# Inverse roots seeded by ScalarE's logarithm and exponential, and row statistics split between VectorE and ScalarE

**Trace summary.** One profiled execution on the slowest core, in us unless ns is written; L12 is line 12 of the kernel. 1 busy time (PEld: TensorE's weight loads), 2 busy tenths in 40 slices (PEclk: granted clock), 3 DMA queues, 4 the chain that ended last, 5 costly groups with the idle time before them and its releaser, 6 DMA issues.

```text
span 1261.4 us, 29339 instructions
## 1 busy us (share of the span) xinstructions
PE 1059.1 (84%) x10925; PEld 787.2 (62%) x10925; DVE 806.9 (64%) x1955; ACT 580.3 (46%) x937; POOL 266.1 (21%) x309
## 2 busy tenths in 40 slices
PE   4799999999988999997988899868439999999930
PEld 2465665656666666665656566545329999999920
DVE  3677787777788887776767676655534444444447
ACT  1366666666655565644436354545212222222214
POOL 1034222232222200002020201120422222222210
PEclk8899999999999999999898988888559999999975
DMA  6005635536440001001010100010147676777654
GB/s 260 27 28 176 197 125 175 172 117 206 141 117 28 11 18 44 10 10 45 10 45 10 46 11 23 16 37 2 58 134 213 209 219 210 217 214 212 203 225 195
DMA packets 94650, 139.27 MB, mean 110 GB/s; under 512 B 11217, under 2 KB 68945, under 8 KB 93105
## 3 DMA queue, kind: packets, MB, share of 16 engines
q1 hardware_dynamic: 87888, 114.98, 29.1%
q0 software_dynamic: 6624, 22.42, 4.6%
HBM read 76.56 MB, written 60.29 MB: 108 GB/s over the span
## 4 chain that ended last, share of the span: by engine, by line
PE 67%; DVE 17%; issue 8%; another core or an unknown queue 3%; ACT 2%; SPq 2%; DMA 2%; DVEq 0%; ACTq 0%; POOLq 0%
PE PS L814 10%; PE PS L825 10%; PE PS L551 9%; PE PS L572 8%; PE PS L521 6%; PE PS L629 4%; DVE part L1108 4%; PE PS L625 4%; PE PS L670 3%; PE PS L643 2%; PE PS L696 2%; PE PS L708 1%; PE PS L803 1%; PE PS L528 1%
## 5 line engine op out<-in xcount | busy, mean ns | idle before, releaser
L1108 DVE TENSOR_REDUCE part<-PS 128x6 f32<-128x768 f32 (+1 forms) x256 | 269.9, 1086 | 92.9 <-PE PS L528 59.8
L891 ACT ACTIVATE pT<-PS 128x768 f32<-128x768 f32 (+1 forms) x256 | 220.8, 915 | 111.8 <-PE PS L551 89.2
L551 PE MATMUL PS<-big 32*128 32x256 f32 (+1 forms) x2048 | 136.4, 380 | 21.0 <-issue 15.7
L572 PE MATMUL PS<-pT,vaug 128*32 128x256 f32 (+1 forms) x2048 | 129.3, 371 | 22.4 <-DVE y L1242 16.1
L1567 POOL TENSOR_SCALAR_AFFINE_SELECT pT<-pT 128x512 f32<-128x512 f32 x128 | 81.6, 638 | 311.4 <-ACT pT L891 307.3
L814 PEld LDWEIGHTS PS<-oT,big 128*128 128x128 f32 x1136 | 140.1, 194 | 5.4 <-ACT oT L1002 1.8
L814 PE MATMUL PS<-oT,big 128*128 128x128 f32 x1136 | 140.8, 278 | 1.0 <-ACT oT L1002 1.0
L551 PEld LDWEIGHTS PS<-big 32*128 32x128 f32 x2048 | 98.3, 189 | 65.0 <-issue 63.2
L825 PE MATMUL PS<-w2s,qkn 128*128 x568 | 134.4, 380 | 0.0
L902 ACT ACTIVATE oT<-PS 128x256 f32<-128x256 f32 x128 | 49.0, 383 | 174.9 <-PE PS L572 148.7
L1002 ACT ACTIVATE oT<-PS 128x256 f32<-128x256 f32 x71 | 27.2, 383 | 189.9 <-PE PS L803 189.9
(11 more groups left out here) (169 smaller groups left out, 1646.5 us busy)
## 6 DMA issues: line engine op xcount, KB each, us to landing
big<-w SPq DMA_DIRECT2D x71, 512.0 KB
xs_dram<-zrow SPq DMA_DIRECT2D x24, 1496.0 KB, 9.3
oT<-xs_dram SPq DMA_DIRECT2D x71, 136.0 KB
xin<-xT SPq DMA_DIRECT2D x16, 256.0 KB, 2.8
w2s<-w POOLq DMA_DIRECT2D x1, 4096.0 KB, 15.3
xb<-x SPq DMA_DIRECT2D x16, 256.0 KB, 11.3
xin<-ctxT SPq DMA_DIRECT2D x16, 256.0 KB, 2.8
big<-p_dram SPq DMA_DIRECT2D x4, 1024.0 KB, 7.9
```

Of the source, the lines that this page charges most:

```text
L551: ins = pe.matmul(o, keys, a[r0:r1, 0, g, q0:T], start=True, stop=True)
L572: ins = pe.matmul(o[PADDED * i:PADDED * (i + 1), q0:T], vaug[:, n % 4, kt, head(g, i), :], pT[:, k % 2, i, kt * T:kt * T + T - q0], start= ...
L891: act.activation(pT[:, k % 2, 2 * half:2 * half + 2, 0:wide], src, ACT.Exp).then_inc((exp_a, exp_b)[half], 1)
L1108: dve.tensor_reduce(dst, src, AX.X, ALU.max, negate=True).then_inc((max_a, max_b)[half], 1)
```

**Timings so far.**

| | before |
|---|---|
| time, median of 3 | 1257.66 us |
| time of the profiled execution | 1263.13 us |
| its span | 1261.4 us |
| TensorE busy, share of the span | 1059.1 us, 84% |
| VectorE busy | 806.9 us, 64% |
| ScalarE busy | 580.3 us, 46% |
| GpSimd busy | 266.1 us, 21% |
| 30 to 390 us, mostly self-attention: TensorE, VectorE, ScalarE busy | 328.0, 272.2, 223.1 us |
| 390 to 700 us, cross-attention: the same | 278.8, 228.7, 165.2 us |
| 1213 to 1261 us, the end: VectorE, ScalarE busy | 33.4, 16.3 us |
| longest parts of the chain of waits | TensorE 67%, VectorE 17%, issue 8% |

**Computes.**

```python
def _layernorm(x, g, b):
    m = jnp.mean(x, axis=-1, keepdims=True)
    v = jnp.mean((x - m) ** 2, axis=-1, keepdims=True)
    return (x - m) * jax.lax.rsqrt(v + EPS) * g + b

# x: 4096 rows of 256 (16 sequences of 256), 16 heads of 16; self-attention, its core:
k = _layernorm(k, kln_g, kln_b); q = _layernorm(q, qln_g, qln_b)
dot = jnp.einsum('bihd,bjhd->bhij', q * scale, k * scale)
att = jax.nn.softmax(jnp.where(causal, -jnp.inf, dot), axis=-1)
out = jnp.einsum('bhij,bjhd->bihd', att, v) @ Wo.T + bo
# the whole:
x = _layernorm(x + self_attention(x))
x = _layernorm(x + cross_attention(x, ctx_1024))   # rotary q and k, no mask
x = _layernorm(x + moe(x))                         # top 2 of 8 experts, 256 -> 512 -> 256, gelu
```

**Modification.** ScalarE makes ln(v + eps) and exp(-0.5 ln), and VectorE makes one Newton step on that in place of the guess and three. The residual sum is made in two halves that also accumulate row sums; ScalarE squares the centred rows with an accumulated sum for their variance. The constants move the root work one quarter on. At the end the groups of tiles are 4, 4, 8, 8, 4, 4 in place of 8, 8, 8, 4, 4, and the next group's moments are taken before a group's roots. On GpSimd each quarter's scatter of routed rows waits for that quarter's scores. The work on biases at the start moves from quarters 1, 2 and 5 to 6, 7 and 8.

```diff
--- before.py
+++ after.py
@@ -36,18 +36,18 @@
 COL_CW, COL_ID = E, E + NE
 TILES = (TOPK * N - P) // P + NE
 ROW_BUFFERS, OUT_BUFFERS, W1_BUFFERS = 5, 3, 4
-NORM_GROUPS = (8, 8, 8, 4, 4)
+NORM_GROUPS = (4, 4, 8, 8, 4, 4)
 CHUNKS = 11
 
 
 
 
 BLOCKS = 2 * B
-QK_AT, V_AT, SQUARE_AT, VAR_AT, CHAIN_AT, SCALE_AT = 0, 2, 2, 2, 2, 4
+QK_AT, V_AT, SQUARE_AT, VAR_AT, CHAIN_AT, SCALE_AT = 0, 2, 2, 2, 3, 4
 TURN_X1, TURN_Q, TURN_K = -1, 5, 6
 SUM_AT, LAY_AT = 2, 3
 SCORE_AT, MAXT_AT, EXP_AT, WEIGH_AT = 8, 12, 13, 14
-OUT_AT, PROJECT_AT, MOMENTS_AT, ROOT_AT, LN_AT = 18, 19, 21, 22, 24
+OUT_AT, PROJECT_AT, MOMENTS_AT, ROOT_AT, LN_AT = 18, 19, 21, 23, 24
 LOGITS_AT = 25
 
 LATE = BLOCKS - 4
...
@@ -345,6 +350,12 @@
         def await_drained(eng, job):
 
             eng.wait_ge(drained_by(job), RING[job] // 2 + 1)
+
+        def columns(normed, ended):
+
+            lo = 2 if ended is not None else 4
+            hi = 4 + 64 if normed is not None and not crossed(normed) else 4
+            return (lo, hi) if hi > lo else None
 
         def tile_rows(n, t):
             return rows_all[:, (n % B) * NT + t, 0:E]
...
@@ -782,9 +793,9 @@
                     count_tokens(routed_at(q, RANK_AT))
                 if q == 0:
                     prepare_gains()
-                elif q == 1:
+                elif q == 6:
                     turn_bias()
-                elif q == 2:
+                elif q == 7:
                     fold_bias()
 
             pe.wait_ge(table_ready, 2)
...
@@ -952,6 +966,36 @@
                 act.activation(sq[:].rearrange("p t e -> p (t e)"), qkn[:, n % 2].rearrange("p t e -> p (t e)"),
                                ACT.Square, scale=float(D) ** -0.5).then_inc(squared, 1)
 
+            def row_variances(n):
+
+                if n is None:
+                    return
+                act.wait_ge(mean_ready, n + 1)
+                if n >= 1:
+                    act.wait_ge(shift_ready, n)
+                for t in range(NT):
+                    ins = act.activation(tile_rows(n, t), y[:, n % 2, t, :], ACT.Square, bias=means[:, n % 2, t:t + 1],
+                                         scale=float(E) ** -0.5, accum_out=vv[:, 2 + t:3 + t])
+                ins.then_inc(row_var, 1)
+
+            n_seed = counting(1)
+
+            def seed_roots(normed, ended):
+                at = columns(normed, ended)
+                if at is None:
+                    return
+                c = slice(*at)
+                if at[1] > 4:
+                    act.wait_ge(head_var, normed + 1)
+                if ended is not None:
+                    act.wait_ge(row_var, ended + 1)
+                else:
+                    act.wait_ge(eps_ready, 2)
+                i = next(n_seed)
+                act.activation(chain[:, 0, c], vv[:, c], ACT.Ln, bias=eps[:, 0:1]).then_inc(log_ready, 1)
+                act.wait_ge(log_ready, i)
+                act.activation(chain[:, 1, c], chain[:, 0, c], ACT.Exp, scale=-0.5).then_inc(seeded, 1)
+
             def normalise(n):
                 if n is None:
                     return
...
@@ -976,11 +1020,14 @@
                 elif r == 2:
                     square(block_at(q, SQUARE_AT))
                 elif r == 3:
+                    seed_roots(block_at(q, CHAIN_AT), block_at(q, ROOT_AT))
                     exp_gap(routed_at(q, RANK_AT))
                     drain_onT(block_at(q, PROJECT_AT))
                 drain_pv(group_at(q, WEIGH_AT))
                 weights(group_at(q, EXP_AT), 0)
                 weights(group_at(q, EXP_AT), 1)
+                if r == 1:
+                    row_variances(block_at(q, MOMENTS_AT))
                 if r == 0:
                     drain_qk(block_at(q, QK_AT), 0)
                     drain_x2T(block_at(q, LN_AT))
...
@@ -1014,13 +1061,29 @@
                     turn_out(j + 1)
                 gelu(j)
 
-            for group, n in enumerate(NORM_GROUPS):
+            def seed_group(group):
+                if group >= len(NORM_GROUPS):
+                    return
+                n = NORM_GROUPS[group]
+                act.wait_ge(moments_ready, group + 1)
+                yy, t0 = ls[:, group % 2, 1, 0:n], ls[:, group % 2, 2, 0:n]
+                act.activation(t0, moments[:, group % 2, 0:n, 1], ACT.Ln, bias=eps[:, 1:2]).then_inc(tail_log, 1)
+                act.wait_ge(tail_log, group + 1)
+                act.activation(yy, t0, ACT.Exp, scale=-0.5).then_inc(tail_seeded, 1)
+
+            def normalise_group(group):
                 act.wait_ge(norm_ready, group + 1)
                 d = halves(group)
-                for i in range(n):
+                for i in range(NORM_GROUPS[group]):
                     ins = act.activation(d[:, 1, i], d[:, 0, i], ACT.Identity, bias=ls[:, group % 2, 4, i:i + 1],
                                          scale=ls[:, group % 2, 1, i:i + 1])
                 ins.then_inc(normed, 1)
+
+            act.preload_act_table_set("natural_log_exp_and_others")
+            seed_group(0)
+            for group in range(len(NORM_GROUPS)):
+                seed_group(group + 1)
+                normalise_group(group)
 
         @block.vector
         def _(dve):
...
@@ -1045,6 +1108,8 @@
             dve.memset(rows_all[:, :, COL_CW:], 0.0)
             dve.memset(zrow[:], 0.0)
             dve.memset(none[:], 0.0)
+            dve.memset(eps[:, 0:1], EPS).then_inc(eps_ready, 1)
+            dve.memset(eps[:, 1:2], 4 * EPS).then_inc(eps_ready, 1)
             dve.tensor_reduce(within[:], ident[:].rearrange("p (i b d) -> p b i d", i=GRP, b=2), AX.XY, ALU.add)
             for b in range(2):
                 dve.tensor_reduce(beyond[:, b:b + 1], ident[:, D * (1 - b):P:PADDED], AX.X, ALU.add)
...
@@ -1087,7 +1152,7 @@
                 dve.wait_ge(vbias_pe, 1)
                 dve.tensor_tensor(bo[:, 1], bank(4)[:, 0:E], bo[:, 1], ALU.add).then_inc(bo_ready, 1)
 
-            n_chain, n_rope, n_y, n_rec, n_route = (counting(1) for _ in range(5))
+            n_chain, n_rope, n_rec, n_route = (counting(1) for _ in range(4))
 
             def maxima(u, half):
                 if u is None:
...
@@ -1115,53 +1180,30 @@
                 dve.tensor_tensor(part[:, n % 2, 1], part[:, n % 2, 1], part[:, n % 2, 2], ALU.min
                                   ).then_inc(combined, 1)
 
-            def columns(normed, ended):
-
-                lo = 2 if ended is not None else 4
-                hi = 4 + 64 if normed is not None and not crossed(normed) else 4
-                return (lo, hi) if hi > lo else None
-
-            def newton(c):
-                v, yy, t0, t1 = chain[:, 0, c], chain[:, 1, c], chain[:, 2, c], chain[:, 3, c]
-                dve.tensor_tensor(t0, yy, yy, ALU.mult).then_inc(chain_link, 1)
-                dve.wait_ge(chain_link, next(n_chain))
-                dve.scalar_tensor_tensor(out=t1, in0=t0, scalar=0.5, in1=v, op0=ALU.mult, op1=ALU.mult
+            n_root = counting(1)
+
+            def take_roots(normed, ended):
+                at = columns(normed, ended)
+                if at is None:
+                    return
+                c = slice(*at)
+                yy, t0, t1 = chain[:, 1, c], chain[:, 2, c], chain[:, 3, c]
+                dve.wait_ge(seeded, next(n_root))
+                dve.scalar_tensor_tensor(out=t0, in0=yy, scalar=-0.5, in1=yy, op0=ALU.mult, op1=ALU.mult
                                          ).then_inc(chain_link, 1)
                 dve.wait_ge(chain_link, next(n_chain))
-                dve.scalar_tensor_tensor(out=yy, in0=t1, scalar=1.5, in1=yy, op0=ALU.subtract, op1=ALU.mult
+                dve.scalar_tensor_tensor(out=t1, in0=vv[:, c], scalar=EPS, in1=t0, op0=ALU.add, op1=ALU.mult
                                          ).then_inc(chain_link, 1)
                 dve.wait_ge(chain_link, next(n_chain))
-
-            def begin_rsqrt(normed, ended):
-                at = columns(normed, ended)
-                if at is None:
-                    return
-                c = slice(*at)
-                if ended is not None and ended >= 1:
-                    dve.wait_ge(row_ready, ended)
-                if at[1] > 4:
-                    dve.wait_ge(head_var, normed + 1)
-                v, yy, t0 = (chain[:, i, c] for i in range(3))
-                dve.tensor_scalar(v, vv[:, c], EPS, None, ALU.add).then_inc(chain_link, 1)
+                dve.scalar_tensor_tensor(out=yy, in0=t1, scalar=1.5, in1=yy, op0=ALU.add, op1=ALU.mult
+                                         ).then_inc(chain_link, 1)
                 dve.wait_ge(chain_link, next(n_chain))
-                dve.tensor_scalar(t0.bitcast(I32), v.bitcast(I32), 1, None, ALU.logical_shift_right
-                                  ).then_inc(chain_link, 1)
-                dve.wait_ge(chain_link, next(n_chain))
-                dve.tensor_scalar(yy.bitcast(I32), t0.bitcast(I32), -1.0, float(MAGIC), ALU.mult, ALU.add
-                                  ).then_inc(chain_link, 1)
```

(125 more changed lines are left out.)

**Forecast.** TensorE was taken to bound the kernel up to the experts, a VectorE chain the last 48 us. Attention 19, tail with load 9 and start 1 sum to 29 us: 1257.7 - 29 = 1228.7, said as 1229 us, range 1208 to 1248 us.

**Outcome.** Change in run time: -4.7%.

The kernel after takes 1199.38 us (median of 4 runs, 1196.83 to 1200.57) against 1257.47 us before (4 runs): a ratio of 0.9532, 95% interval 0.951 to 0.9553, so 58.1 us faster. The forecast was 1229 us, 29 us faster.

What follows compares the result with a forecast made beforehand.

Steps and rivals of the forecast that it cites:

- 19 us in attention: Attention blocks: removing TensorE's waits on VectorE gains 22 us at best over self and cross blocks, booked as 19 us.
- 9 us in the tail: After the experts: smaller first load saves 2.4 us, shorter chains between groups 7.6 us less 1 us for the last seed.
- 1 us at the start: Start of the kernel: moving the bias work out of the first quarters may give 1 us.
- the 23.0 us wait behind the rotation: Attention: TensorE's eight waits behind the rotation, ahead of which VectorE's row statistics stand, were counted among the removable waits.
- 0.4 us a block: Cross-attention: gain counted for each of 16 cross blocks, part of the 22 us at best.
- 1 us each: Self-attention: gain counted for each of 16 self blocks, as only TensorE's waits can go; part of 22 us at best.
- The smaller first load: Tail: the first load takes 6.86 us for eight tiles; four should take some 2.4 us less.
- 6.6 us were forecast: Tail chain: 2.6 us in each of five groups becomes about 0.9 us in six, 7.6 us less 1 us for last seed.
- The risk that was named: Attention: in-order ScalarE holds back evictions and weights over 1.3 us a block, costing 42 us, giving 1270 us; slower 0.04.

**Why the prediction was wrong.**

The sum had the right side and half of the size: 29 us forecast, 58.1 us measured, and 1199.38 us lie below the stated range of 1208 to 1248 us. It was made of 19 us in attention, 9 us in the tail and 1 us at the start.

**The main cause is the new wait on GpSimd that spreads the scatters of routed rows, to which the sum gave no term at all.** With that wait alone added to the kernel before, it took 1228.82 us against 1261.23 us (ratio 0.9743), 32.4 us less; with it alone taken out of the kernel after, it took 1232.35 us, 31.7 us more than after (0.9783 in place of 0.9532 of before). In the kernel before eight indirect transfers left GpSimd back to back. During such a burst ScalarE and VectorE took up work 4.2 to 7.0 us after TensorE had ended what it depends on, where 0.07 us was seen outside, and they idled for up to 6.7 us. TensorE then starved and its granted clock fell to the 1.2 GHz level for some microseconds. The nine blocks 22 to 31, with five bursts, took 282.2 us in the kernel before and 251.0 us in the kernel after: 18.1 us less idle time and 13.1 us less busy time for the same matmuls. With the scatters spread in the kernel before and nothing else changed they took 248.6 us.

**The step that failed was the reading of the 23.0 us wait behind the rotation.** TensorE stood 23.0 us in eight waits for VectorE's rotation of queries and keys in cross-attention. The prediction took them as waits for VectorE's work, because the row statistics stand ahead of the rotation, and booked 0.4 us a block for their removal. But its longest single wait was 5.6 us, and no work ahead of the rotation is that long: the statistics of a block are two of 0.42 us and two aggregates, 0.40 us together. VectorE was idle for 5.3 to 6 us before the rotations in question, released by something that the profile could not name, each time from within GpSimd's burst until 1.7 to 1.8 us after its last scatter. With the statistics gone and the bursts left in, this wait was 27.6 us in the nine blocks, its longest 6.1 us (25.5 and 5.6 us in the kernel before), and the blocks took 280.3 us. The relief of VectorE was worth about 2 us there. With the bursts spread and the statistics kept it was 10.1 us, its longest 1.8 us; with both changed it was 7.7 and 1.1 us.

**In the self blocks, 1 us each was forecast and 0.1 us came.** VectorE's residual sum did stop TensorE, and that wait did vanish; VectorE was busy for 32.2 us less over eight blocks (138.4 to 106.1 us), 4.0 us a block. But a block went only from 22.9 to 22.8 us. Of TensorE's waits over these eight blocks, 9.6 us for the residual sum went; 4.8 us for ScalarE's evictions of the turned queries and keys came (0.6 us a block), and its "issue" time rose from 2.8 to 6.9 us, together 8.9 us. A wait taken away gives only what the next one leaves over. With the start and the spread both put into the kernel before, it took 1217.39 us (ratio 0.9654, where the kernel after has 0.9532), so that roots, statistics and tail together were worth 15.4 us, and about 10 us of it, not 19, lie ahead of the experts.

Where these 10 us lie can be read by comparing that kernel's trace with after: 4.4 us up to block 0's maxima, 4.8 us over the self blocks, mostly at blocks 14 to 16 where cross-attention joins, and 6.7 us between block 31 and the experts; the nine routing blocks give 1.7 us back. Why they lie there no run separates. These are single profiles, whose spans differ by 20.8 us where the ratios say 15.4.

**The start was booked at 1 us and is worth 9.7 to 11.2 us.** With the bias work put back into quarters 1, 2 and 5 the kernel after took 1210.93 us (ratio 0.9609), and TensorE, in order, stood for 9.94 us on a load before the second half of block 0's projections (8.99 us in the kernel before, under 1 us in the kernel after). In the kernel before the same move brought 11.2 us on top of the spread. The page before hinted at it: its first slice has TensorE 4 tenths busy and the second 7. The prediction named the move and did not ask what TensorE waited for there.

**The tail was forecast at 9 us and gave 5.2 us.** The smaller first load paid as said: from the last expert matmul to the first sum it is 9.4 us in place of 11.8 us, 2.4 us less. From the first sum to the end it is 38.3 us in place of 41.1 us, 2.8 us less, where 6.6 us were forecast. The chain between groups did shrink, to four short instructions, but ScalarE's scaling moved onto the path. Chain of waits of the tail after (start us, length us, what):

```profile
1172.87 0.06 DVE ls L1535
1172.95 0.17 DVE ls L1538
...
1173.51 2.21 DVE w2s L1518
...
1179.82 4.05 ACT big L1078 x8
...
1185.02 4.05 ACT w2s L1078 x8
...
1190.21 1.09 ACT w2s L1078 x2
```

Where 2.6 us stood between a group's moments and the next sum (1226.02 to 1228.61 in the kernel before), 0.6 us is left (1172.87 to 1173.51). ScalarE now makes the next group's seed before it scales this one, and VectorE's moments wait until a scaling has freed their buffer, twice for 1.6 us; at the end two groups are scaled one behind the other, 4.0 us where one of 2.1 us was left before.

**The risk that was named did not come.** ScalarE's added squares (two of 0.51 us a block, with 0.20 us each to read the accumulator), logarithm and exponential cost about 2 us a block, as estimated, and held back no more than the 0.6 us above.

The Trainium skill, "SBUF — State Buffer", section "Who interferes with whom", says that "DMA never contends with a compute engine", as a rule on the ports of SBUF. As to the data moved, a run with short rows agrees: with 64 in place of 1088 bytes a row scattered by the kernel before, the nine blocks took 278.2 us against 282.2 us. But the bursts of indirect transfers did hold back the compute engines, by 4.2 to 7.0 us in the burst looked at; whether at a port or elsewhere no run shows, and taken as a rule for a kernel's time the measurement decides. The Trainium skill, "DMA: Bandwidth & Descriptors", section "SWDGE vs HWDGE vs iDMA", says that for transfers issued from GpSimd a core of it computes the descriptors in software; the traces are in keeping with it, with 0.97 us on GpSimd for each scatter, at 64 bytes a row as at 1088.

**What to carry to other kernels.**

Look at the longest single wait in a row and not at its total: a wait of 5.6 us behind instructions of 0.4 us is no wait for their work, and idle time released by nothing that the profile names should be laid beside what GpSimd and the queues do at that moment. Indirect transfers issued in a row from GpSimd can stall the other engines; pace them by a semaphore that they need not wait for otherwise. When a wait of the busiest engine is to be removed, ask which wait ends just before it, since only the difference is gained.

**What the runs showed of the hardware.**

Back-to-back indirect transfers of GpSimd made the other engines idle until a release that the profile puts down to nothing recorded: 5.3 to 6 us on VectorE before four rotations, 6.7 us once before a copy, and 3.4 to 5.7 us ten times on ScalarE in the kernel before, VectorE's all ending 1.7 to 1.8 us after the last scatter of the burst, with DMA engines a third busy in the window read. In the kernel after without the spread VectorE's idle stretches were 7.0 to 7.8 us. Groups of four still made one such stretch of 2.5 to 3.7 us, in the last batch with a second of 1.8 to 1.9 us; pairs with 3.8 to 6.1 us between them made none. That the rows' size doesn't matter was not expected: with 64 bytes a row the stretches were 3.2 to 6.6 us. Such a stall is paid twice, once as idle time and again as granted clock, which averaged 0.56 and 0.87 in the two windows of 6 us behind it.
